# Layer 1 attention: short operations on two heads made once, over views of both heads

**Trace summary.** One profiled execution on the slowest core, in us unless ns is written; L12 is line 12 of the kernel. 1 busy time (PEld: TensorE's weight loads), 2 busy tenths in 40 slices (PEclk: granted clock), 3 DMA queues, 4 the chain that ended last, 5 costly groups with the idle time before them and its releaser, 6 DMA issues.

```text
span 3049.6 us, 44660 instructions
## 1 busy us (share of the span) xinstructions
PE 2785.1 (91%) x16824; PEld 2351.4 (77%) x16824; DVE 1933.6 (63%) x4541; ACT 1310.7 (43%) x2160; POOL 182.9 (6%) x234
## 2 busy tenths in 40 slices
PE   5989999878887999999998788979999999999999
PEld 4888899755675888788886566658887878889998
DVE  5455444578776688878454676775988884543443
ACT  2456455444232434343443443233343434455554
POOL 1000000110022000000101110130000000000000
PEclk9899999899897999999999898989999999999999
DMA  2010111000010111101110000002010110011111
GB/s 89 21 35 29 35 49 63 27 1 1 25 34 20 70 35 42 35 28 49 35 41 1 15 1 19 29 18 77 28 35 28 42 49 22 16 62 49 42 49 42
DMA packets 33807, 105.87 MB, mean 35 GB/s; under 512 B 4220, under 2 KB 8931, under 8 KB 33213
## 3 DMA queue, kind: packets, MB, share of 16 engines
q1 hardware_dynamic: 33597, 103.02, 10.3%
HBM read 100.91 MB, written 2.10 MB: 34 GB/s over the span
## 4 chain that ended last, share of the span: by engine, by line
PE 70%; DVE 22%; issue 4%; ACT 3%; POOL 1%; SPq 0%; DMA 0%; DVEq 0%; ACTq 0%; POOLq 0%
PE wide L1101 12%; PE wide L1102 12%; PE wide L1103 11%; PE wide L1516 10%; PE bank L1116 5%; PE bank L1101 4%; PE bank L1103 3%; PE bank L1102 3%; DVE tiny L2183 2%; PE wide L1413 2%; DVE P L2427 2%; DVE MASK L2428 2%; DVE P L2436 1%; DVE MASK L2434 1%; PE bank L1601 1%
## 5 line engine op out<-in xcount | busy, mean ns | idle before, releaser
L1836 ACT ACTIVATE H_raw<-wide,cols 128x512 f32<-128x512 f32 x544 | 373.6, 688 | 860.0 <-PE wide L1103 859.2
L1516 PE MATMUL wide<-W_raw,H_raw 128*128 128x256 f32 x2176 | 520.9, 383 | 22.1 <-DVE X L2298 22.1
L1101 PE MATMUL wide<-XT_hi,W_hi 128*128 128x512 f32 x1088 | 476.9, 438 | 4.4 <-ACT H_raw L1836 2.2
L1516 PEld LDWEIGHTS wide<-W_raw,H_raw 128*128 128x128 f32 x2176 | 411.8, 191 | 87.4 <-issue 25.5
L1102 PE MATMUL wide<-XT_lo,W_hi 128*128 128x512 f32 x1088 | 430.8, 396 | 0.0
L1103 PE MATMUL wide<-XT_hi,W_lo 128*128 128x512 f32 x1088 | 428.8, 394 | 0.0
L2291 DVE TENSOR_TENSOR H_lo<-H_raw,H_hi 128x512 fp32r<-128x512 f32 x272 | 188.3, 692 | 242.6 <-ACT H_hi L1839 240.9
L1101 PE MATMUL wide<-W_hi,H_hi 128*128 128x256 f32 x1088 | 312.2, 287 | 2.9 <-DVE X L2298 2.9
L1102 PE MATMUL wide<-W_lo,H_hi 128*128 128x256 f32 x1088 | 311.8, 287 | 0.0
L1103 PE MATMUL wide<-W_hi,H_lo 128*128 128x256 f32 x1088 | 311.7, 287 | 0.0
L1103 PEld LDWEIGHTS wide<-XT_hi,W_lo 128*128 128x128 f32 x1088 | 206.6, 190 | 47.7
(11 more groups left out here) (290 smaller groups left out, 4997.2 us busy)
## 6 DMA issues: line engine op xcount, KB each, us to landing
W_raw<-in_blocks SPq DMA_DIRECT2D x136, 512.0 KB, 3.5
V_raw<-in_blocks SPq DMA_DIRECT2D x37, 512.0 KB, 3.7
X<-in_x SPq DMA_DIRECT2D x4, 512.0 KB, 7.4
V_whole<-in_up_embed SPq DMA_DIRECT2D x2, 1024.0 KB, 4.9
out<-X SPq DMA_DIRECT2D x4, 512.0 KB, 4.2
P<-in_ctxw SPq DMA_DIRECT2D x5, 256.0 KB, 5.8
rows<-in_rows SPq DMA_DIRECT2D x1, 1024.0 KB, 5.4
P<-in_ctxw SPq DMA_DIRECT2D x5, 128.0 KB, 6.1
```

What stands on the lines that cost most here:

```text
L1101: e.matmul(out, lh, rh, start=first, stop=False, skip_group_check=True)
L1516: m = e.matmul(out, raw[:, i * P:(i + 1) * P], j.wd[f // 4].hold.it[2][:, f % 4 * D:(f % 4 + 1) * D], start=f == 0 and i % 2 == 0, stop=f ...
L1836: e.activation(raw[:, :], j.ups[p].it[:, :], ACT.Gelu, bias=bias).then_inc(j.gelu[p][0], 1)
```

**Timings so far.**

| what | value |
|---|---|
| median of 3 runs | 3049.58 us (3047.15 to 3050.44) |
| the profiled execution | 3051.41 us, span 3049.6 us |
| busy TensorE, VectorE, ScalarE | 91%, 63%, 43% |
| chain that ended last | TensorE 70%, VectorE 22%, issue 4%, ScalarE 3% |
| 624 to 705 us (81 us) | TensorE 65.0, VectorE 62.5, ScalarE 39.2 us busy, granted clock 0.91 |
| 1780 to 1866 us (86 us) | TensorE 70.2, VectorE 68.2, ScalarE 40.4 us busy, granted clock 0.89 |

**Task.**

```python
x = x + tanh(g_xattn[1]) * L1_xattn(ctx_768, layernorm(x), mask, ...)
# in it, for one head of one sequence:
#   scores  = q @ concat(k_ctx, k_tokens).T      1024 x (77 + 1024)
#   attn    = softmax(scores)                    one maximum and one sum over both parts
#   out     = attn @ concat(v_ctx, v_tokens)
```

**Patch.** One view `two` of the small words and one view `ctx_parts` of the context words, each over both heads, replace the views of one head. The maxima of the context scores of both heads are taken in one instruction ahead of the scores of head 0. The sum of sums, the reciprocal and the product on context words are made once for both heads; they wait for the exponentials of head 1. The product on the 1024 words of each head stays one per head.

```diff
+                    two = tn[:, 0:16].rearrange("p (r o) -> p r o", o=8)
+                    ctx_parts = j.q.sc.it[:, 2 * j.h * KC:(2 * j.h + 2) * KC].rearrange("p (r k) -> p r k", k=KC)
                     if p == 0:
                         wait_free(j.tn)
                         e.wait_ge(*j.q.sc_at)
+                        e.tensor_reduce(two[:, :, 1], ctx_parts, X_AXIS, ALU.max)
                         for r in range(2):
-                            h, o = 2 * j.h + r, 8 * r
-                            e.tensor_reduce(tn[:, o + 1:o + 2], j.q.sc.it[:, h * KC:(h + 1) * KC], X_AXIS, ALU.max)
+                            o = 8 * r
                             e.wait_ge(*j.scored[r])
                             e.tensor_reduce(tn[:, o:o + 1], wide[r][:, :], X_AXIS, ALU.max).then_inc(*steps.next())
                             e.wait_ge(*steps.at)
                             e.tensor_reduce(tn[:, o + 3:o + 4], tn[:, o:o + 2], X_AXIS, ALU.max, negate=True).then_inc(j.top[r][0], 1)
                     elif p == 1:
+                        e.wait_ge(*j.ctx_exp[1])
+                        e.tensor_tensor(two[:, :, 6], two[:, :, 4], two[:, :, 5], ALU.add).then_inc(*steps.next())
+                        e.wait_ge(*steps.at)
+                        e.reciprocal(two[:, :, 7], two[:, :, 6]).then_inc(*steps.next())
+                        e.wait_ge(*steps.at)
+                        e.tensor_tensor(ctx_parts, ctx_parts, along(two[:, :, 7], 2, KC), ALU.mult)
                         for r in range(2):
-                            h, o = 2 * j.h + r, 8 * r
-                            pb, ctx_part = j.pb[r].it[3], j.q.sc.it[:, h * KC:(h + 1) * KC]
-                            e.wait_ge(*j.ctx_exp[r])
-                            e.tensor_reduce(tn[:, o + 6:o + 7], tn[:, o + 4:o + 6], X_AXIS, ALU.add).then_inc(*steps.next())
-                            e.wait_ge(*steps.at)
-                            e.reciprocal(tn[:, o + 7:o + 8], tn[:, o + 6:o + 7]).then_inc(*steps.next())
-                            e.wait_ge(*steps.at)
-                            e.tensor_scalar(ctx_part, ctx_part, tn[:, o + 7:o + 8], None, ALU.mult)
-                            e.tensor_scalar(pb[:, :], pb[:, :], tn[:, o + 7:o + 8], None, ALU.mult).then_inc(j.normal[r][0], 1)
+                            pb = j.pb[r].it[3]
+                            e.tensor_scalar(pb[:, :], pb[:, :], tn[:, 8 * r + 7:8 * r + 8], None, ALU.mult).then_inc(j.normal[r][0], 1)
```

**Forecast.** One chain through TensorE, VectorE and ScalarE was taken to bound layer 1's 32 two-head steps. 32 x 0.6 is 19 us, taken as 15 for slack: 3049.6 + 15 = 3065 us, range 3055 to 3071.

**After the run.** New time over old: 1.0051, so slower.

| | before | with the change |
|---|---|---|
| median of 10 runs each | 3049.14 us (3046.15 to 3051.78) | 3065.20 us (3054.02 to 3070.23) |
| ratio | | 1.0051, 95% interval 1.0039 to 1.0063 |
| profiled execution, span | 3051.41, 3049.6 us | 3062.95, 3061.1 us |
| VectorE instructions, busy | 4541, 1933.6 us | 4413, 1920.0 us |
| chain: TensorE, VectorE, issue, ScalarE | 70, 22, 4, 3% | 68, 21, 5, 4% |

A forecast was written before the change was run, and what follows sets the result against it.

The forecast's parts named there:

- both kinds of pair: The two pairs of each layer 1 tile: about 0.6 us longer, passed on in the other through TensorE's wait for L2162.
- 21 us of VectorE's busy time: Layer 1's two-head steps: fewer sums, reciprocals, products and maxima remove some 0.65 us of VectorE work per pair, 21 in all.
- the rival: In layer 1's pairs VectorE's throughput, not the wait for head 1, sets the time: near 3030 us; faster given 0.1.
- some slack: A few pairs beside router and token work can absorb delay, so 19 us was taken as 15.

**Why the prediction was right in its time, and what its sum left out.**

The main cause of the slower kernel is the wait for the second head's exponentials that now stands ahead of all the normalising. Before, VectorE added, inverted and multiplied for head 0 while ScalarE worked on head 1. Merging those small operations over both heads makes even the 0.75 us product on head 0's 1024 words wait for head 1. With the sums and reciprocals per head again, and the maximum and the context product still merged, the kernel took 3051.9 us against 3049.7 before; the change took 3065.2. With that wait alone added to the kernel before, it took 3103.7 us, in part by TensorE's clock.

Point by point:

- The prediction said that the last normalised word would come 2.1 us after the last exponential, where it came 1.45 us after it before, so that a pair grows by 0.6 us. The trace has 2.08 us (665.31 to 667.39), and pairs at the full clock grew by 0.6 us (9.29 to 9.88) and 0.48 us (9.91 to 10.39). The delay passed on in both kinds of pair, as said. For the second kind it named one wait of TensorE, that for the scaling of the queries (L2162), which VectorE does behind the products. The trace of the changed kernel has two such waits. The first transposes wait for the addition to X (L1940), also behind the products, and start before that scaling ends (657.78); only the eight transposes after them, at 657.84, start behind it:

```profile
656.91 0.48 DVE L1940 SCALAR_TENSOR_TENSOR X<-bank,tg,X 128x256 f32<-128x256 f32 x1
...
657.31 0.47 DVE L2162 TENSOR_SCALAR QT<-bank,cols 128x256 f32<-128x256 f32 x1
...
657.54 0.41 PE L1116 MATMUL bank<-ident,SC 128*77 128x128 f32 x2 [0.65 <-DVE X L1940]
```

- It estimated 0.30 us for the two-head product, from a product of 308 words; it took 320 ns. The instructions after it start 0.24 us later, against 0.17 to 0.18 for each of the two of one head, so the merger of this product is worth some 0.1 us. The Trainium skill, VectorE: DVE Perf Modes, in "The perf-mode tier table", has 32-bit `tensor_scalar` at twice the rate of 32-bit `tensor_tensor`. The trace agrees in direction: 1024 words took 747 ns in the one and 1224 ns in the other. The merger turned the first form into the second.
- It said that the maximum taken out between the heads gains nothing, as ScalarE goes from one head to the next without a pause. This holds: ScalarE starts its two heads 1.45 us apart with the change and 1.46 before.
- It took 21 us of VectorE's busy time as removed, the sum of the durations. Busy time fell by 13.6 us, because neighbours overlap in VectorE (a product of 0.26 us is followed by the next start after 0.18) and the durations count the overlap twice. Nothing hung on that number but the rival, in which VectorE's throughput sets the pair. That rival is refuted: the busy time fell and the kernel became slower.
- The sum was 32 pairs x 0.6 us = 19 us of delay, less some slack, 15 in all, and it had no term for TensorE's clock. The delay was about that. Take for each of the 15 places of a stretch the shortest distance between pairs that was seen there, for the change also in the profile with TensorE kept busy, and for one place of the kernel before that of its kind: they add up to 152.8 us before and 159.1 with the change, 12.6 us of delay in both stretches. The twelfth place was never seen at the full clock before, and its 10.48 us holds some lost clock (the length of a stretch times what its granted clock lacks to 1). With the 0.6 us by which the like second place grew (9.40 to 10.00) taken for it, the delay is 14.7 us. The stretches grew by 20.3, so by this estimate 6 to 8 us of it is the lower clock there, which went from 0.93 and 0.92 to 0.88 and 0.90.
- That clock term was left out without a reason, and it did no harm to the forecast, since the time of the whole kernel hardly shows it. In the profiled executions the rest of the kernel had 10.5 us less lost clock with the change and was 8.8 us shorter. In the means of all executions the lost clock is 141.2 us with the change and 138.1 before, 3 us more. So of the 16 us some 3 at most are the clock's, and the delay of 13 to 15 us is the rest. Why the rest lost less while the stretches lost more, no run shows; that the two nearly cancelled was luck for a sum that had neither.
- That the clock can be a cost and not only a companion was shown on the kernel before with the wait alone added: eight useless transposes in TensorE's idle time took it from 3103.7 to 3084.6 us, and the granted clock of its two stretches from 0.83 to 0.93 and 0.95. On the change itself five such transposes took 9.2 us out of the two stretches of one profiled execution, but the median stayed at 3065.3 us; there the clock's share is seen in the stretches only.

**What to carry to other kernels.**

Merging short operations over two items saves their fixed time once, but ties the first item to the end of the second. Before merging, ask what the engine did for item one while item two was being made: here 1.1 us of VectorE's work (648.62 to 649.68 in the kernel before) lay in ScalarE's shadow, and 0.5 to 0.6 us a pair was the price of giving that up. Leave the wide operation of the first item where it was. Merging only what is needed at the end then does no harm, but here it also gained nothing: 3051.9 us for 3049.7. Then count TensorE's idle time at the new wait as well, since a short wait can cost more behind it than in it: with the wait alone, 1.1 us of waiting was followed by 2.6 us of slower matmuls in every second pair.

**What the runs showed of the hardware.**

TensorE's clock fell to half without a long pause: with the wait alone it fell five times between 640 and 750 us, and TensorE was idle there for 1.39 us at the longest. In the kernel before, TensorE sat idle 1.38 us in each pair ahead of its second value products, and steady pairs ran at a granted clock of 1.00. With the wait alone it had that pause and a second one of 1.08 us, which began 2.4 us after the end of the first:

```profile
668.35 1.09 PE L1448 MATMUL bank<-P,V 128*64 128x128 f32 x16 [1.38 <-DVE P L2203]
...
671.84 0.68 PE L1116 MATMUL bank<-ident,SC 128*77 128x128 f32 x2 [1.08 <-DVE H_whole L2197]
```

The clock went to 0.50 at about 670.9 there, when the second pause had only begun, so what went before it counts too. In every second pair it stayed down for some 7 us. With pauses of 1.25 and 0.71 us, as in the change, it fell in some pairs and not in others that look alike. The Trainium skill, TensorE: Matmul & The Clock Gate, in "What's actually happening", tells of two states, 1.2 and 2.4 GHz, set by how busy the array was; the trace agrees, with nothing but 0.50 and 1.00 in the slices that hold no switch. The price at the lower state, in this kernel: score matmuls 3.75 us in place of 1.99, eight transposes 1.92 in place of 1.09.

Useless matmuls in a pause can be worth their time: eight transposes, 1.03 us, saved 2.6 us in five of ten slow pairs of the kernel with the wait alone, and 1.2 us or more in four others. In the kernel before, five of them cost 10 us in the median, a ratio of 1.0028 (1.0010 to 1.0045), though its two stretches took 319.3 us for 318.4.

The spread of one kernel's executions went with the granted clock. The fastest of 23 executions of the kernel before took 3040.15 us at a mean clock of 0.958, the slowest 3058.34 us at 0.952. These 0.006 of 3050 us are 18 us of lost clock, and the times differ by 18 us.
